# Modulation setup inside the retention program; residuals and gates stored by quarters

**Profile.** The page is one execution under the profiler, slowest core; times in us unless marked ns, Lnnn a source line. Parts: engine busy times, 40 slices in busy tenths (PEclk is TensorE's granted clock), DMA queues, the critical chain, the costliest instruction groups (busy, mean ns, idle before and its releaser), DMA issues. The chain is left out here.

```text
span 3613.1 us, 59818 instructions
## 1 busy us (share of the span) xinstructions
PE 3256.2 (90%) x17316; PEld 1907.2 (53%) x17317; DVE 2330.0 (64%) x5701; ACT 1628.0 (45%) x2465; POOL 1418.9 (39%) x1752
## 2 busy tenths in 40 slices
PE   4999999698996999998799699999999975799998
PEld 3566666575662444444566223333333254688887
DVE  2465564576885888986466488898888667222322
ACT  0323322453553666666244266666666622233332
POOL 0345445344774444443366400000000057355555
PEclk7999999899996999999899799999999988899999
DMA  2000000001447343331366654434443154444442
GB/s 91 15 22 22 15 22 3 16 12 43 153 149 146 120 119 119 119 119 52 122 213 204 152 126 109 102 98 105 108 104 95 36 204 137 164 142 143 148 141 75
DMA packets 273643, 369.21 MB, mean 102 GB/s; under 512 B 45186, under 2 KB 230642, under 8 KB 273522
## 3 DMA queue, kind: packets, MB, share of 16 engines
q1 hardware_dynamic: 253042, 314.17, 27.4%
q0 software_dynamic: 16640, 50.48, 6.4%
q10 hardware_dynamic: 3840, 3.15, 0.7%
HBM read 249.17 MB, written 128.18 MB: 104 GB/s over the span
## 5 line engine op out<-in xcount | busy, mean ns | idle before, releaser
L1301 DVE TENSOR_REDUCE full_mx<-full_psS 128x1 f32<-128x512 f32 x1024 | 660.6, 686 | 128.5 <-PE full_psS L1154 126.8
L1243 ACT ACTIVATE full_pT<-full_psT 128x1024 f32<-128x1024 f32 x512 | 497.1, 1021 | 256.9 <-PE full_psT L1175 251.7
L1243 ACT ACTIVATE causal_pT<-causal_psT 128x1024 f32<-128x1024 f32 (+3 forms) x512 | 338.7, 709 | 216.1 <-PE causal_psT L1175 215.6
L1154 PE MATMUL full_psS<-full_ks,full_qs 96*128 96x512 bf16 x1024 | 363.2, 397 | 20.8 <-DMA full_ks<-parts_dram 18.9
L1368 POOL TENSOR_SCALAR_AFFINE_SELECT causal_pT<-causal_pT 128x256 f32<-128x256 f32 x512 | 205.9, 408 | 348.6 <-ACT causal_pT L1243 343.1
L1175 PE MATMUL full_psT<-full_qs,full_ks 98*128 98x512 bf16 x1024 | 313.2, 388 | 32.8 <-DMA full_qs<-full_mrow 32.4
L1301 DVE TENSOR_REDUCE causal_mx<-causal_psS 128x1 f32<-128x384 f32 (+1 forms) x512 | 301.0, 618 | 6.4 <-PE causal_psS L1158 4.0
L1360 POOL TENSOR_TENSOR full_vp<-full_vd,full_one 128x256 f32<-128x256 f32 x64 | 37.2, 610 | 679.3 <-PE full_psO L1186 657.4
L1154 PE MATMUL causal_psS<-causal_ks,causal_qs 96*128 96x128 bf16 (+3 forms) x1024 | 274.0, 310 | 22.9 <-DMA causal_ks<-parts_dram 19.6
L1154 PEld LDWEIGHTS full_psS<-full_ks,full_qs 96*128 96x128 bf16 x1024 | 99.9, 98 | 343.9 <-DVE full_mx L1301 227.9
L1186 PE MATMUL full_psO<-full_pT,full_vp 128*32 128x512 f32 x2048 | 278.8, 617 | 0.9 <-ACT full_pT L1243 0.6
(11 more groups left out here) (269 smaller groups left out, 5915.6 us busy)
## 6 DMA issues: line engine op xcount, KB each, us to landing
exp_w<-in_moe_W SPq DMA_DIRECT2D x35, 1024.0 KB, 6.4
parts_dram<-rot_parts SPq DMA_DIRECT2D x16, 1536.0 KB, 6.0
causal_qs<-parts_dram SPq DMA_DIRECT2D x384, 64.0 KB, 2.2
parts_dram<-mid_parts SPq DMA_DIRECT2D x16, 1536.0 KB, 6.0
full_qs<-parts_dram SPq DMA_DIRECT2D x384, 64.0 KB, 2.2
causal_ks<-parts_dram SPq DMA_DIRECT2D x360, 64.0 KB, 2.2
full_ks<-parts_dram SPq DMA_DIRECT2D x360, 64.0 KB, 2.2
exp_rt<-rows_dram SPq DMA_DIRECT2D x35, 260.0 KB, 3.0
```

The costliest lines, as they stand in the source:

```text
L1154: last = nc.tensor.matmul(psS[:, m, 0:seen(qt)], qs[p1][0:KS, h, qt * P:(qt + 1) * P], ks[p1][0:KS, h, 0:seen(qt)], start=True, stop=not b ...
L1243: nc.scalar.activation(pT[:, u % 2, 2 * pr:2 * pr + 2, first_q(u):T], psT[:, pr, :, first_q(u):T], ACT.Exp, scale=HD ** -0.5).then_inc(exp ...
L1301: nc.vector.reduce_max(out, scores, axis=AX.X).then_inc(max_done, 1)
```

**Timings so far.**

| what | before |
|---|---|
| time, median of 3 runs | 3626.11 us (3614.43 to 3626.88) |
| the profiled execution | 3614.91 us, its span 3613.1 us |
| granted TensorE clock, mean | 0.948 of full speed |
| TensorE, VectorE, ScalarE, GpSimd busy | 90%, 64%, 45%, 39% of the span |
| 0 to 53 us: TensorE busy | 27.90 us |
| 53 to 90 us: TensorE busy, granted clock | 11.28 us, 0.59 |
| 90 to 130 us: TensorE busy, granted clock | 35.49 us, 0.87 |
| 2230 to 2530 us (full attention): TensorE busy, granted clock | 288.51 us, 0.98 |
| residual stores, x and gates, us to landing (median) | 3.5 and 11.6 |
| maxima rows, us to landing, lowest, median, highest | 1.6, 1.7, 8.6 |

**Task.**

```python
mod = (silu(c) @ wmod).reshape(16, 6, 1, 256)
sa, ca, ga, sb, cb, gb = (mod[:, n] for n in range(6))
ga, gb = sign(ga) * maximum(abs(ga), 0.25), sign(gb) * maximum(abs(gb), 0.25)
h = layernorm(x) * (1 + ca) + sa
x = x + ga * block_a(h)      # layer 0: retention and feed-forward; layer 1: attention
h = layernorm(x) * (1 + cb) + sb
x = x + gb * block_b(h)      # layer 0: channel mix; layer 1: full attention, then four experts
```

**Patch.** The setup program is gone. Its loads, products and vector work stand in the retention program: the first table's rows and columns ahead of the first transposes, the second table's between the first batch's retention product and its transposes back. The products are made once, as rows (16 x 1536, three parts of 512); the columns are transposed from the rows. The gates' vector work stands in batch 0's step and works on four gates at once. Elsewhere, in the full attention, the store of residuals and gates is cut in four, one quarter for each group, and each waits for the group's maxima rows. The diff, cut to its core (the removed setup program is printed above):

```diff
+        PARTS = 6 * C // T
+        COLUMN_PARTS = (SA, CA, SB, CBM)
+        wmod = [sb(f"wmod{l}", [P, CB, 6 * C]) for l in range(2)]
+        cT, sg = sb("cT", [P, 2, CB, B]), sb("sg", [P, 2, CB, B])
+        outmod = sb("outmod", [B, len(MROWS), C])
+        mask, bo = sb("mask", [P, P]), sb("bo", [B, C])
+        rows_sb = sb("rows_sb", [B, 2, 6, C])
+        sign, size = sb("sign", [B, 2, 2, C]), sb("size", [B, 2, 2, C])
+        rowmod = lambda l, first, n: rows_sb[:, l].rearrange("b n c -> b (n c)")[:, first:first + n]
...
+        rows_out = lambda n: psF[0:B, n, :] if n < 2 else psY[0:B, 0:2, :].rearrange("p j c -> p (j c)")
+        columns_out = lambda part: psY[:, 2, part * CB * B:(part + 1) * CB * B].rearrange("p (m b) -> p m b", b=B)
...
+            def load_wmod(l):
+                sp.dma_start(wmod[l][:], d[f"wmod{l}"].rearrange("(k p) n -> p k n", p=P)).then_inc(wmod_loaded[l], 16)
+
+            for l in range(2):
+                sp.dma_start(cT[:, l], d[f"cT{l}"].rearrange("(k p) b -> p k b", p=P)).then_inc(c_loaded, 16)
             load_x(0)
+            sp.dma_start(k.ident[:], d["ident"]).then_inc(ident_loaded, 16)
+            load_wmod(0)
+            sp.dma_start(k.cols[:], d["cols"]).then_inc(cols_loaded, 16)
             sp.dma_start(w_ret[:], d["W_ret"].rearrange("(k p) n -> p k n", p=P)).then_inc(w_ret_loaded, 16)
             for n, ap in rowb.items():
                 sp.dma_start(ap[:], d["rows"][ROWS.index(n)].partition_broadcast(P)).then_inc(rows, 16)
+            sp.wait_ge(x_loaded, 16)
+            load_x(1)
             for ap, src in ((w1, "W1"), (w2, "W2")):
                 sp.dma_start(ap[:], d[src].rearrange("(k p) n -> p k n", p=P)).then_inc(weights, 16)
-            sp.wait_ge(x_loaded, 16)
-            load_x(1)
+            load_wmod(1)
+            sp.dma_start(mask[:], d["mask"]).then_inc(extras_loaded, 16)
+            sp.dma_start(bo[:], d["rows"][ROWS.index("bo")].partition_broadcast(B)).then_inc(extras_loaded, 16)
+            sp.wait_ge(x_loaded, 32)
+            load_x(2)
+            sp.wait_ge(rows_done, 1)
+            sp.dma_start(k.mrows_dram.rearrange("r b c -> b r c"), outmod[:]).then_inc(mrows_stored, 16)
+            sp.wait_ge(mrows_stored, 16)
             load_gate(0)
-            with sp.Fori(1, B - 1) as b:
+            sp.wait_ge(gate_done, 1)
+            load_gate(1)
...
+                if first:
+                    rows_of_modulation()
                 norm2(b)
 
+            def columns(l):
+
+                dve.wait_ge(col_ps, l + 1)
+                for part in COLUMN_PARTS:
+                    last = nc.vector.tensor_scalar(
+                        k.mod[:, l, part * CB:(part + 1) * CB, :], columns_out(part),
+                        1.0 if part in (CA, CBM) else 0.0, None, ALU.add)
+                last.then_inc(col_done, 1)
+
+            def rows_of_modulation():
+                steps = [0]
+
+                def follow(instruction):
+
+                    steps[0] += 1
+                    instruction.then_inc(row_step, 1)
+                    dve.wait_ge(row_step, steps[0])
+
+                dve.wait_ge(mod_read, 2 * PARTS)
+                dve.wait_ge(extras_loaded, 32)
+                gates = rows_sb[:, :, GA:GB + 1:GB - GA, :]
+                follow(nc.vector.tensor_scalar(sign[:], gates, 0.0, -0.5, ALU.is_ge, ALU.add))
+                follow(nc.vector.scalar_tensor_tensor(size[:], gates, 4.0, sign[:], ALU.mult, ALU.mult))
+                nc.vector.scalar_tensor_tensor(outmod[:, 0:4, :].rearrange("b (l n) c -> b l n c", l=2), size[:], 0.5,
+                                               sign[:], ALU.max, ALU.mult)
+                nc.vector.tensor_scalar(outmod[:, MROWS.index((1, CBM)), :], rows_sb[:, 1, CBM], 1.0, None, ALU.add)
+                nc.vector.tensor_tensor(outmod[:, MROWS.index((1, SB)), :], rows_sb[:, 1, SB], bo[:], ALU.add)
+                nc.vector.tensor_copy(k.mask_bf[:], mask[:]).then_inc(rows_done, 1)
+
+            dve.wait_ge(c_loaded, 32)
+            dve.wait_ge(sig_done, 1)
+            nc.vector.tensor_tensor(sg[:], sg[:], cT[:], ALU.mult).then_inc(silu_done, 1)
+            nc.vector.memset(k.half[:], 0.5).then_inc(consts_done, 1)
             norm0(0)
+            columns(0)
+            dve.wait_ge(ident_loaded, 16)
+            nc.vector.tensor_copy(k.ident_bf[:], k.ident[:])
             dve.wait_ge(rows, 16 * len(rowb))
+            dve.wait_ge(cols_loaded, 16)
+            dve.wait_ge(consts_done, 1)
             nc.vector.tensor_scalar(half_b_ret[:], k.cols[:, COLS["b_ret"][0]:COLS["b_ret"][0] + CB], 0.5, None,
                                     ALU.mult)
             nc.vector.tensor_tensor(hbias[:], rowb["ln1_bias"][:], rowb["b2"][:], ALU.add).then_inc(init, 1)
             retention(0)
             norm1(0)
             norm0(1)
+            columns(1)
...
-            def step(b, last=False):
-                gates(b)
+            def step(b, first=False, last=False):
+                if not first:
+                    gates(b)
                 ln1.rsqrt(nc, k, pool, b + 1)
                 if not last:
                     ln0.rsqrt(nc, k, pool, b + 2)
+                if first:
+                    gates(b)
                 ln2.rsqrt(nc, k, pool, b)
...
+            def modulation_rows(l):
+                pe.wait_ge(wmod_loaded[l], 16)
+                pe.wait_ge(mod_read, PARTS * l)
+                pe.wait_ge(col_done, l)
+                for n in range(PARTS):
+                    for kb in range(CB):
+                        last = nc.tensor.matmul(rows_out(n), sg[:, l, kb, :], wmod[l][:, kb, n * T:(n + 1) * T],
+                                                start=(kb == 0), stop=(kb == CB - 1))
+                    last.then_inc(mod_ps, 1)
+
+            def modulation_columns(l):
+                pe.wait_ge(mod_read, PARTS * (l + 1))
+                for part in COLUMN_PARTS:
+                    for cb in range(CB):
+                        last = nc.tensor.transpose(columns_out(part)[:, cb, :], rowmod(l, part * C + cb * P, P),
+                                                   k.ident[0:B, 0:B])
+                last.then_inc(col_ps, 1)
+
+            pe.wait_ge(silu_done, 1)
+            modulation_rows(0)
+            pe.wait_ge(ident_loaded, 16)
+            modulation_columns(0)
             transpose_h(0)
             pe.wait_ge(w_ret_loaded, 16)
             retention_product(0)
+            modulation_rows(1)
             transpose_back(0)
+            modulation_columns(1)
             transpose_h1(0)
             pe.wait_ge(weights, 32)
+            pe.wait_ge(col_done, 2)
...
+            def read_rows(l):
+                for n in range(PARTS):
+                    act.wait_ge(mod_ps, PARTS * l + n + 1)
+                    nc.scalar.activation(rowmod(l, n * T, T), rows_out(n), ACT.Copy).then_inc(mod_read, 1)
+
+            act.wait_ge(c_loaded, 32)
+            nc.scalar.activation(sg[:], cT[:], ACT.Sigmoid).then_inc(sig_done, 1)
+            read_rows(0)
+            act.wait_ge(col_done, 1)
             modulate(0)
             act.wait_ge(init, 1)
             sigmoid(0)
+            read_rows(1)
+            act.wait_ge(cols_loaded, 16)
             scale_h1(0)
...
-            def store_residual(b):
-
-                rows = k.residual_dram[bass.ds(b * T, T)]
-                nc.gpsimd.dma_start(rows[:, 0:C].rearrange("(j p) c -> p j c", p=P), k.x[:, bass.ds(b * J, J), :]
-                                    ).then_inc(residual_stored, 16)
-                nc.gpsimd.dma_start(rows[:, C:2 * C], k.mrows_dram[3, b].partition_broadcast(T)
+            def store_residual(b, g):
+
+                pool.wait_ge(m_loaded[g % 2], 32 * (2 * b + g // 2 + 1))
+                rows = k.residual_dram[b * T + g * P:b * T + (g + 1) * P]
+                nc.gpsimd.dma_start(rows[:, 0:C], k.x[:, b * J + g, :]).then_inc(residual_stored, 16)
+                nc.gpsimd.dma_start(rows[:, C:2 * C], k.mrows_dram[3, b].partition_broadcast(P)
                                     ).then_inc(residual_stored, 16)
...
-                    if u == U - 1 and not causal:
-                        store_residual(b)
+                    if u % J == 0 and not causal:
+                        store_residual(b, u // J)
...
             if not causal:
-                pool.wait_ge(residual_stored, 32 * B)
+                pool.wait_ge(residual_stored, 32 * GROUPS)
...
-        with cleared(nc):
-            setup_phase(nc, k, d)
```

More of the change, by code:

```diff
@@ L53, in over_tiles @@
     return ap.unsqueeze(1).to_broadcast([P, J, C])
[L56 to L152, removed]
@@ L237, in retention_phase @@
         init, hbias_done = sem("init"), sem("hbias_done")
+        c_loaded, ident_loaded, cols_loaded = sem("c_loaded"), sem("ident_loaded"), sem("cols_loaded")
+        wmod_loaded, extras_loaded = [sem(f"wmod_loaded{l}") for l in range(2)], sem("extras_loaded")
```

(16 more changed lines are left out.)

**Effect.** The kernel now needs 2.8% less time.

The changed kernel takes 3518.41 us, the median of 4 runs (3511.28 to 3520.6); in the same measurements the kernel before takes 3620.99 us (3614.43 to 3626.88). The ratio is 0.9717, with a 95% interval of 0.9697 to 0.9738: faster, by 102.6 us between the medians and by 97.1 us between the two profiled spans (3613.1 and 3516.0 us).

The account below looks back on a forecast made before the run. The prediction took the setup ahead of the retention and 15 stalls on late maxima rows as the removable time: 39 + 43 = 82 us, from 3626 us to about 3539 us (some runs lie at 3615 us), between 3518 and 3563 us.

Parts of the forecast that it names:

- The start, forecast at 39 us: Start of the kernel: modulation begins some 41 us earlier, second table's product delays transposes back about 2 us; about 39 us gained.
- its product takes 8 us: First table's product at the start: 12 instructions of 512 columns, at 5.37 us for 8, make 8 us.
- the 4.5 us that the forecast left for it: Start, behind the first table's product: eight small transposes and two us of x transposes, modulation starting near 23 us.
- the second table's product delays the transposes back by 2 us: Retention's start: another 8 us product falls mostly into TensorE's 6.14 us wait and delays the transposes by about 2 us.
- the 41 us less 2 us of the forecast: Start: modulation some 41 us earlier than 64.60 us, less about 2 us delay of the transposes back.
- the gates' vector work has slack: Start: the vector work for the gates sits before the wait for the first block's output, where there is slack.
- The attention, forecast at 43 us: Full attention: late rows of maxima stall TensorE 15 times; 15 times 3 us is 45 us, counted as 43 us.
- one stall costs about 3 us: Full attention: TensorE idles 2.12 us, then the same eight matmuls take 1.94 us instead of 1.06 us.
- The path by which the time would have ended slower: Full attention: 128 stores hold up rows in all 64 groups by 3 us, losing 147 us; held unlikely, slower 0.03.

**Why the prediction came out as it did.**

The main cause of the measured gain, outright: of the 97 us between the two profiled executions, 53.6 us come from the full attention, where a store of one gate row to 512 rows of DRAM no longer holds up the transfers that TensorE waits for, and 45.1 us from the start, of which 23.9 us are the cheaper form of the modulation table with a semaphore for each load, and 21.2 us its overlap with the retention. With the whole store put back alone the attention took 811.4 us in place of 755.4 us, with its 15 waits of 32.4 us; with the setup kept as a program of its own in the new form, the first feed-forward output product came 21.2 us later than in the changed kernel. The forecast was 82 us, 3539 us in all; 3518.4 us was measured. That lies in the range of 3518 to 3563 us by 0.4 us, and two of the four runs lie below it: luck, and no support for the sum. The direction and both places were right, both sizes too small, and the mechanism in the attention right only in part.

The start, forecast at 39 us, gave 45.1 us. That the first table's weights would be there at about 10.5 us held: 10.74 us. That its product takes 8 us failed: it was sized by twelve times 0.67 us, the rate of the retention product, which ran at a granted clock of 0.68. The first eight instructions took 5.11 us, 0.64 each, but the last four 1.88 us, 0.47 each, and the eight transposes of x behind them 1.09 us in place of 1.97 us before. So the product took 6.8 us and not 8 us, and all that stands between it and the modulation 2.5 us and not the 4.5 us that the forecast left for it: the modulation started at 20.09 us and not at 23 us. That the second table's product delays the transposes back by 2 us failed as well, for the same reason: it took 5.3 us and not 8 us, and ended while VectorE was still working on their input, for which they waited another 0.89 us. Against the 41 us less 2 us of the forecast, 44.5 us and another 0.6 us were gained. That the gates' vector work has slack held: at the first output product, the first modulation of channel mix and the first maxima rows of both attentions the changed kernel is 45.1 to 45.6 us ahead.

The attention, forecast at 43 us, gave 53.6 us. The term "one stall costs about 3 us" was mis-sized: 53.6 us over 15 stalls is 3.6 us. The waits themselves, 32.4 us, went entirely. At 2.2 us a stall the forecast had them right. The rest is mostly the clock, and it was counted on one group of matmuls alone: the same eight matmuls took 1.94 us after a stall, at a granted clock of 0.50, and 1.06 us otherwise, at 1.00. Over the three large groups of matmuls it came to 19.8 us, 1.3 us a stall and not 0.9 us. The granted clock of the attention was 0.96 before, with 41.0 us at 0.50 in nine stretches, and 0.98 after, with none; with the whole store put back alone the same matmuls took 957.9 us again, in place of 935.4 us. The Trainium skill, "TensorE: Matmul & The Clock Gate", section "Part 1: The HAM clock gate", has two levels, 1.2 GHz after idling and 2.4 GHz when busy; the near halving of 1.94 us to 1.06 us agrees with it.

Why the rows of maxima were late was half understood. The forecast blamed a store of 1 MB that stands ahead of them, and trusted the order: quarters after the rows. It misread its own timeline in this: at 2127.45 us only the x half of the store, 512 KB, was issued ahead of the rows (2128.21 us); the gate's half was issued at 2128.27 us. With quarters sent ahead of the rows the attention took 756.0 us against 755.4 us, so the order is not needed. With the whole store sent after the rows it took 799.7 us: all rows but one came in time, but the next transfer, the store of the attention output, was late, VectorE waited for it before it overwrote that tile, and TensorE waited 24.5 us for VectorE. So the size of a piece matters, and not of every piece: x whole (512 KB) ahead of the rows cost nothing, 755.3 us; the gates whole (512 KB) ahead of the rows gave 16 waits, 56.8 us in all, and an attention of 859.3 us, longer than before the change. There the gate's store was issued ahead of the rows; in the kernel before, the quick x half was first and the gate's store was issued with the rows, which is likely why 1 MB hurt less than its half, but no run separates that. And with the same 512 KB read from 512 rows of x in place of the one gate row the attention took 755.3 us and packets that had needed 570 to 980 ns needed about 160 ns. What is slow is the gate's store, one row of 1 KB in DRAM copied to 512 rows of DRAM, and it is slow by its source. The quarters make it quicker only in part: 722 of the packets of GpSimd's queue still take over 400 ns, 1661 before. Above all they make it short, 128 reads, so that the rows land before they are missed.

The path by which the time would have ended slower, that each of the 128 small stores holds up a row and the kernel ends near 3734 us, did not occur even with the quarters sent ahead of the rows: two waits in 64 groups, 1.1 us in all, because a quarter delayed the rows by 1.4 us in the median and they have about 6 us (in the kernel before, issued at 2128.21 us and wanted at 2134.55 us).

What stays open: what it is of the source that makes the gate's store slow, and why the other queue gets nothing meanwhile. The run with rows of x changed at once how many rows are read, the tensor, and that the rows lie one behind the other. One row read again and again is not slow wherever it goes: a gate row of the same table, read 128 times into the on-chip memory, came in packets of 1024 bytes of 44 ns in the median. The Trainium skill, "DMA: Bandwidth & Descriptors", section "Queues, rings and completion order", has a DMA engine alternate between its queues packet by packet. The trace does not show that in this case: while the gate's store ran whole, 92 of its packets passed in 5 us and none of the other queue's, with eight stack loads issued on it. No run here tells whether the loads were held up in the engines or before them, and so whether the engines had anything to alternate with; that six issues stretched from 2.9 to 6.6 us when the whole store came after the rows speaks for a jam ahead of the engines, but does not show it.

**What to carry to other kernels.**

A broadcast from one DRAM row to many DRAM rows was a slow copy here that filled all DMA engines (94.3% busy at 75 GB/s); where others wait for small transfers, cut it in pieces, or try to read it from many rows. When such a copy has been found in the way of one transfer, moving it behind that one only hands the stall to the next transfer in line; look at its duration before its place. And price a stall of TensorE with the slower matmuls behind it, which were another 60% on top of the waits here (19.8 us on 32.4 us) and 83% with the gate's half of the store whole (47.3 us on 56.8 us), and a first product by both rates that the trace shows, not by the slow one alone.

**What the runs showed of the hardware.**

- Packets of 4096 bytes that copied one DRAM row to many DRAM rows took 570 to 980 ns, those that copied different rows of another tensor 159 ns, those from the on-chip memory 175 to 191 ns. With the slow ones the engines were 94.3% busy at 75 GB/s. Packets of 1024 bytes that read one DRAM row 128 times into the on-chip memory took 44 ns.
- While these packets ran, a transfer of 4 KB on the other queue that usually lands in 1.7 us took up to 9.8 us, and in another run the issue of six loads took 6.61 us in place of 2.89 us.
- Twelve products of the same shape ran at 0.64 us each in the first eight and 0.47 us in the last four, in the first 18 us of the execution. The retention product behind them took 6.57 us at a granted clock of 0.55; before the change it took 5.37 us at 0.68. TensorE had idled 1.6 us ahead of it in both.
- With TensorE stalled 15 times for 32.4 us in an attention of 809.0 us, its clock was granted at 0.50 in nine stretches of 41.0 us in all; without the stalls, in none.
